# The histogram's 392 sign operations on ScalarE, written out instead of looped

**Profile.** One profiled execution on the slowest core, in us unless ns is written; L12 is line 12 of the kernel. 1 busy time (PEld: TensorE's weight loads), 2 busy tenths in 40 slices (PEclk: granted clock), 3 DMA queues, 4 the chain that ended last, 5 costly groups with the idle time before them and its releaser, 6 DMA issues.

```text
span 6874.1 us, 120647 instructions
## 1 busy us (share of the span) xinstructions
PE 4502.4 (65%) x24175; PEld 3132.1 (46%) x24175; DVE 3865.4 (56%) x9150; ACT 2485.7 (36%) x5008; POOL 4676.9 (68%) x4342
## 2 busy tenths in 40 slices
PE   5651776776888666665777774556888887887000
PEld 4431666665555333333444443444554555665000
DVE  6662998887444544443444444997444445999000
ACT  6650554554444111111111112444555554555000
POOL 7771776776765566665666667776776776775777
PEclk9995887887999766667888885556999998888555
DMA  4449776776777444444665665997776776887111
GB/s 106 103 103 45 210 211 188 208 209 186 218 216 209 89 68 67 69 69 79 122 124 118 124 120 140 272 269 230 210 209 189 210 210 194 247 250 231 47 45 41
DMA packets 1434301, 1075.02 MB, mean 156 GB/s; under 512 B 906178, under 2 KB 1087746, under 8 KB 1434204
## 3 DMA queue, kind: packets, MB, share of 16 engines
q1 hardware_dynamic: 1107820, 931.20, 44.9%
q0 software_dynamic: 225920, 141.24, 15.2%
q10 hardware_dynamic: 100464, 1.61, 3.1%
HBM read 710.83 MB, written 391.04 MB: 160 GB/s over the span
## 4 chain that ended last, share of the span: by engine, by line
POOL 40%; issue 20%; DMA 13%; DVE 11%; PE 10%; ACT 2%; ACTq 1%; DVEq 1%; SPq 1%; POOLq 0%
POOL stack L683 16%; POOL V L675 7%; POOL T L675 7%; POOL got L683 6%; DMA T<-summed,idx_sum 5%; DMA V<-summed,idx_sum 5%; POOL out_rows L663 4%; PE bank L712 3%; DVE key L1479 2%; DVE nres L1416 2%; PE bank L875 2%; PE bank L809 1%; ACTq L975 1%; PE bank L864 1%; ACT summed L1054 1%
## 5 line engine op out<-in xcount | busy, mean ns | idle before, releaser
L786 PE MATMUL bank<-eye,stack 128*128 128x128 f32 x2744 | 518.1, 321 | 823.3 <-DVE stack L1294 234.8
L1479 DVE TENSOR_TENSOR_SCAN key<-side,key,bank 64x512 f32<-64x512 f32 x686 | 870.4, 1269 | 275.0 <-PE bank L884 253.3
L683 POOL DMA_INDIRECT stack<-G,idx_src_own x784 | 765.0, 976 | 317.9 <-issue 264.4
L683 POOL DMA_INDIRECT stack<-T,idx_src_own x784 | 748.9, 955 | 289.1 <-issue 289.1
L675 POOL DMA_INDIRECT V<-summed,idx_sum x392 | 623.9, 1592 | 380.6 <-ACT summed L1054 263.4
L675 POOL DMA_INDIRECT T<-summed,idx_sum x392 | 621.7, 1586 | 362.1 <-ACT summed L1054 239.4
L786 PEld LDWEIGHTS bank<-eye,stack 128*128 128x128 f32 x2744 | 357.1, 163 | 926.9 <-issue 926.2
L1335 DVE TENSOR_TENSOR_SCAN back<-side,back,bank 64x512 f32<-64x512 f32 x196 | 249.3, 1272 | 909.1 <-PE bank L772 896.4
L911 PE MATMUL bank<-wide,brows 128*68 128x512 f32 (+7 forms) x1568 | 730.8, 632 | 0.0
L1054 ACT COPY summed<-bank 128x272 f32<-128x272 f32 (+1 forms) x196 | 74.3, 379 | 1593.5 <-DMA V<-summed,idx_sum 824.0
L1003 ACT ACTIVATE wide_n<-bank 128x512 f32<-128x512 f32 x686 | 412.1, 601 | 486.0 <-PE bank L796 477.5
(11 more groups left out here) (251 smaller groups left out, 9895.6 us busy)
## 6 DMA issues: line engine op xcount, KB each, us to landing
side<-same_d SPq DMA_DIRECT2D x784, 128.0 KB
T<-nres SPq DMA_DIRECT2D x294, 256.0 KB
nrows<-T SPq DMA_DIRECT2D x294, 256.0 KB
src_rows<-src_d SPq DMA_DIRECT2D x196, 256.0 KB
shared<-T SPq DMA_DIRECT2D x196, 256.0 KB
G<-nres SPq DMA_DIRECT2D x196, 256.0 KB
nrows<-G SPq DMA_DIRECT2D x196, 256.0 KB
T<-res SPq DMA_DIRECT2D x294, 128.0 KB
```

Of the source, the lines that this page charges most:

```text
L683: pool.indirect_dma_start(into[q][:, j, 0:w], None, table[p.fwd], bass.IndirectOffsetOnAxis(idx_all[p.fwd_idx][:, cols[j]], 0)).then_inc(g ...
L786: last = T.transpose(tile_of(bank[b][0:width, :], j), stack[q][:, j, 0:width], eye[:, :])
L1479: V.tensor_tensor_scan(key[b][0:D, :], side[q][:, :], a, key[1 - b][0:D, EG - 1:EG], p.agg[0], p.agg[1]).then_inc(s["agg_ready"].sem, 1)
```

**Old kernel.**

| what | value |
|---|---|
| time, median of 3 | 6920.45 us (6918.22 to 6924.61) |
| the profiled execution: its time, its span | 6875.85 us, 6874.1 us |
| mean granted clock of TensorE | 0.792 |
| PE busy | 4502.4 us (65%) |
| DVE (VectorE) busy | 3865.4 us (56%) |
| ACT (ScalarE) busy | 2485.7 us (36%) |
| POOL (GpSimd) busy | 4676.9 us (68%) |
| histogram, 18 to 482 us: PE, DVE, ACT busy | 298.55, 298.94, 314.01 us |
| first gather of the first graph phase | 651.96 us |

**Task.**

```python
deg = jnp.maximum(jax.ops.segment_sum(jnp.ones(dst.shape, jnp.float32), dst, num_segments=100000), 1.0)
deg_isqrt = deg ** (-0.5)
x = _layernorm(x + _L0_gnn_ref(x, deg_isqrt[:, None], src, dst, 100000), axis=-1)
x = _layernorm(x + _L1_gnn_ref(x, L1_gnn_W_lin, ...), axis=-1)
...
# in the second layer, for edge ends s:
deg = jax.ops.segment_sum(jnp.ones_like(s, x.dtype), s, num_segments=n)
```

**Modification.** ScalarE's loop over 98 groups with four columns in its body becomes a Python loop that writes out 392 waits and 392 sign operations. The semaphore values, and the columns of the bias operand, are constants in place of sums of a register. The loops of VectorE and TensorE stay.

```diff
         def _(act):
             A = nc.scalar
             act.wait_ge(dve_chain, 2)
-            with act.Fori(0, GROUPS) as i:
-                for j in range(ET):
-                    c = i * ET + j
-                    act.wait_ge(hot_used, c + 1)
-                    A.activation(hot_hi[0][j % 2][:, :], count_up[:, 0:H3], ACT.Sign,
-                                 bias=hi_f[0][:, span(c, 1)]).then_inc(step_ready, 1)
+            for c in range(COLS):
+                act.wait_ge(hot_used, c + 1)
+                A.activation(hot_hi[0][c % 2][:, :], count_up[:, 0:H3], ACT.Sign,
+                             bias=hi_f[0][:, span(c, 1)]).then_inc(step_ready, 1)
             act.wait_ge(pe_chain, 1)
```

**After the run.** Run time went down by 0.73%.

| | before | after |
|---|---|---|
| time, median of 4 | 6922.53 us (6918.22 to 6928.79) | 6871.56 us (6866.63 to 6880.44) |
| ratio, 95% interval | | 0.9927 (0.991 to 0.9944) |
| span of the traced execution | 6874.1 us | 6869.0 us |
| ScalarE busy | 2485.7 us | 2370.6 us |
| table loads in the histogram | 98 | 1 |

The kernel is 51 us faster.

The account below looks back on a forecast made before the run. ScalarE's table load in each turn was taken to hold up the histogram, then small-packet stores to set the path. 88 us gained there, less 15 to 20 us of store delay, left 70 us: 6850 us, range 6828 to 6884.

Parts of the forecast that it names:

- the table load at the head of each loop turn: Histogram, ScalarE: a 1.28 us load in each of 98 turns delays the signs; written out, one load in all.
- The pace without loads: Histogram: every pair of columns runs at 1.84 to 2.0 us, 74 to 105 us less in all, taken as 88.
- The stores' delay: Seven small-packet stores into XH after the histogram: sharing DMA engines for 90 us delays them 15 to 20 us, at most 27.
- The gathers and copies do not move: Beside the stores: GpSimd's gathers stay at 1.27 us each to about 515 us, copies beside them, holding engines at 0.49.
- Later phases only move forward: After the preparation: later phases only start earlier, so the 70 us of gain remain.
- A load ahead of every sign: Histogram written out: about 2 us a column on ScalarE, some 780 us, kernel about 7230 us; chance of slower 0.03.

**Why the prediction held, and where it was off.**

The forecast was 6850 us, a gain of 70 us, made of 88 us from the histogram less 15 to 20 us of delay in the stores behind it. The kernel took 6871.56 us, a gain of 51 us; measured once more, with the kernel before on the same chip, the gain was 39 us (6922.89 and 6884.33 us). The direction and the cause of the gain were right. The delay of the stores was too small by a factor of about three, and its working rested on gathers that would not move, which they did. The histogram gave 10 us more than forecast, which made up for a part of that by luck; the rest of the error stayed within the stated range.

- **The main cause of the gain is the table load at the head of each loop turn.** ScalarE's loop loaded its table 98 times, 1.28 us each, ahead of a sign that TensorE waited for. Two columns with a load took 2.88 us and two without 1.84 us, about 1.0 us in each of 98 turns of four columns. Written out, one load is left. On one chip the histogram's closing products start at 484.5 us before and at 386.8 us after: 98 us. With the loop kept but with two turns of 196 columns, and so two loads, the last sign started at 390.9 us, against 385.1 us written out and 483.0 us before, and the kernel took 0.9936 of before; so it is the number of loads, while constants and straight code are worth at most 6 of the 98 us. The Trainium skill, "ScalarE activation tables: per-element evaluation and per-set limits", section "Table sets in the compiler and the runtime", says that the back end places the loads per block; by that rule, the counts of 98, 2 and 1 agree.
- **The pace without loads.** Forecast: 1.84 to 2.0 us for two columns, taken at 88 us of gain. Measured: 368 us for 196 pairs, 1.88 us each, the quick end of that, and 98 us of gain. TensorE then waits 0.3 to 0.4 us for VectorE, and no longer for ScalarE.
- **The stores' delay is the term that was mis-sized.** The seven stores of node fields in 16-byte packets, which the first graph phase waits for, start 98 us earlier and so run beside GpSimd's gathers, SyncE's stores into XA and its copies of x into XH. The delay was taken as 15 to 20 us, at most 27, for 90 us of such company, by counting the others' DMA share of 0.49 against the 1.65 that the stores make alone. On one chip the seven stores took 165 us before (513.4 to 678.3) and 215 us after (415.7 to 630.6): 50 us. In company their queue moved 19311 packets in 50 us, alone 31546, a loss of 39%. The share that others have while the engines are half idle did not tell what they take in company: SyncE's queue took 32.6% of the engines ahead of the stores and 62.6% beside them, for fewer packets (8547 against 11840 in 50 us), and the stores had 62.9%. The Trainium skill, "DMA: Bandwidth & Descriptors", section "Queues, rings and completion order", says that each DMA engine goes round the queues that have work and drains a whole packet, typically some 9 to 17 descriptors, from one before it turns to the next. All three queues moved on side by side here, which agrees. That such turns are why the queue of small packets loses so much is not shown: no run varied the packet size.
- **Which traffic.** With the copies of x into XH moved into the first half of the preparation, the stores took 141 us in the kernel written out, and 174 us in the loop of two turns on the same chip with the copies where they were; in the kernel before, where they run alone but for their first microseconds, they took 131 us. So of 43 us of delay on that chip about 33 came from the copies, and 10 are left for gathers, XA stores and the rest. The kernel with early copies took 6779.12 us against 6866.49 us for the kernel before, 87 us less; early copies with the old loop took 0.9995 of before.
- **"The gathers and copies do not move" was wrong.** The gathers ended at 515 us before and at 544 to 546 us after, held back as the stores were (GpSimd waited 40.8 us for XA's stores, 13 times), and on the chip with both traces the last copy was issued at 555.4 us in place of 528.8 us. The stores still ended last, at 631 us, so neither stood at the end of the path. But both made the company longer: the stores had it from 415.7 to 555.4 us, 140 us and not 90. An estimate from the two packet rates: alone all the way, the 100352 packets of the seven stores would take 159 us, and the loss of 39% over 140 us of company adds 54 us. That makes 213 us, where 215 were measured; with 90 us of company the loss would have been 35 us. So the error of the term is in the rate and in the length of the company, by this estimate somewhat more in the rate.
- **Later phases only move forward: held.** At the first gather of the graph phases the two kernels on one chip are 47.7 us apart, at the end of the span 52.5 us; the 47.7 us are the histogram's 98 us less the stores' 50 us.
- **A load ahead of every sign**, the way to a slower kernel, did not come: the straight line has one in all.

**What to carry to other kernels.**

Count the table loads of a ScalarE loop: here the one in the body was paid in every turn, and a body of 196 columns removed nearly as much of it (92 us) as a straight line (98 us). When a stage ends earlier, ask what runs beside the transfers that follow it: traffic with a DMA share of 0.49 made a chain of small packets about 30% longer here (165 to 215 us). Transfers that nothing needs soon are best issued before that chain: on one chip the kernel with two loads and the copies where they were gained 45 us, and the straight line with early copies 87 us.

**What the chip showed that was not expected.**

- The same kernel before took a median of 6866.49 us on one chip and 6922.89 us on another. Its seven stores took 131 us on the first and 165 us on the second, which is 34 of the 56 us; on the second the first reverse phase was also longer, 998 us against 985 us. What sets the two chips apart is not shown. The first trace of the kernel before had 137 us for the stores, though that kernel's timed executions took 6918 to 6929 us. Times are compared here between kernels of one chip.
- A load of 1283 ns cost the histogram about 1.0 us a turn, less than its own length. TensorE waited 1.39 us for the sign that came behind a load, and 0.41 us for VectorE's mask at the same place in the kernel after; so a part of the load lay in time in which TensorE waited for VectorE anyway. The Trainium skill, "ScalarE: Activation LUTs", section "What ACT_TABLE_LOAD costs", gives about 1283 ns and a drain of about 1380 ns for every switch to a different set. The 1283 ns agree. A drain of that length does not show on either side of these loads: in the kernel before, ScalarE was idle for 0.75 us ahead of the load of 408.18 us, and the load ended at 409.46 us, just ahead of the next signs:

```profile
409.48 0.92 ACT L957 ACTIVATE hot_hi<-count_up,hi_f 128x262 bf16<-128x262 f16 x2
```

The loop has the sign function alone, so its loads repeat a set and do not switch, and no run here shows the cost of a switch.
